# Expert gates computed transposed, with each tile's gate weights brought by a DMA

**Profiler page.** How to read it: one execution, slowest core, us unless ns; L and a number is a source line. 1 busy time by engine, 2 the same in 40 slices (tenths; PEclk the granted TensorE clock), 3 DMA queues, 4 the chain that set the end, 5 groups by cost and what they waited for, 6 DMA issues and landing times.

```text
span 187.4 us, 3343 instructions
## 1 busy us (share of the span) xinstructions
PE 156.2 (83%) x785; PEld 107.7 (57%) x785; DVE 126.0 (67%) x447; ACT 81.1 (43%) x294; POOL 123.2 (66%) x111
## 2 busy tenths in 40 slices
PE   7998999978997876755588999789999999889900
PEld 5765765554654454443445766556666777579700
DVE  0389999999999999999666774423444443404960
ACT  2534444444343522255234555535555555400470
POOL 7587555553889888853785787787775555643760
PEclk9999999999999999999789999999999999999995
DMA  4897000000000000113410164645433110118651
GB/s 124 216 419 296 3 2 2 0 0 0 28 23 11 28 28 30 43 50 86 105 36 26 49 164 136 185 127 145 115 102 87 42 42 28 45 42 266 210 152 44
DMA packets 16657, 16.58 MB, mean 88 GB/s; under 512 B 2704, under 2 KB 14480, under 8 KB 16512
## 3 DMA queue, kind: packets, MB, share of 16 engines
q1 hardware_dynamic: 14336, 11.68, 21.0%
q0 software_dynamic: 2304, 4.69, 7.4%
HBM read 9.64 MB, written 6.73 MB: 87 GB/s over the span
## 4 chain that ended last, share of the span: by engine, by line
DVE 35%; PE 26%; issue 14%; SPq 7%; DMA 6%; POOL 6%; ACT 2%; DVEq 1%; POOLq 0%; ACTq 0%
PE bank L686 12%; DVE prod L934 10%; PE bank L698 7%; DVE num L941 7%; PE bank L706 3%; POOL zbuf L461 3%; DMA zin<-zbuf 2%; DVE bank L952 2%; PE bank L530 2%; DVE qk L906 2%; DMA pl<-both 2%; SPq L384 2%; PE bank L678 2%; DVE state_m L919 2%; DVE rden L958 1%
## 5 line engine op out<-in xcount | busy, mean ns | idle before, releaser
L494 POOL DMA_INDIRECT both<-yout,zin x39 | 37.4, 960 | 17.8 <-DVE yout L1182 12.3
L442 POOL TENSOR_TENSOR kv<-v,qk 128x1152 f32<-128x1152 f32 x16 | 34.9, 2180 | 16.3 <-DVE qk L906 16.1
L461 POOL DMA_INDIRECT zbuf<-rows,slot x32 | 31.5, 986 | 14.2 <-issue 7.8
L686 PE MATMUL bank<-w_g,zinT 128*128 x78 | 40.3, 598 | 0.6 <-ACT zinT L855 0.6
L1182 DVE COPY yout<-bank 128x128 f32<-128x128 f32 x39 | 11.3, 291 | 34.7 <-PE bank L698 33.7
L698 PEld LDWEIGHTS bank<-w_l,actT 128*128 128x128 f32 x156 | 23.2, 190 | 19.4 <-issue 16.7
L545 PE MATMUL bank<-kv,C 128*128 128x432 f32 (+1 forms) x96 | 33.6, 486 | 0.0
L698 PE MATMUL bank<-w_l,actT 128*128 x156 | 23.9, 276 | 1.1 <-ACT actT L865 1.1
L545 PEld LDWEIGHTS bank<-kv,C 128*128 128x128 f32 x96 | 17.0, 190 | 12.7 <-issue 12.1
L934 DVE TENSOR_TENSOR prod<-bank,qk 128x432 f32<-128x432 f32 (+1 forms) x48 | 23.7, 548 | 0.0
L860 ACT ACTIVATE gelu<-bank 128x256 f32<-128x256 f32 x39 | 15.0, 384 | 17.5 <-PE bank L686 17.5
(11 more groups left out here) (123 smaller groups left out, 261.6 us busy)
## 6 DMA issues: line engine op xcount, KB each, us to landing
zin<-zbuf SPq DMA_DIRECT2D x39, 65.0 KB, 2.0
w_g<-in_gate_w SPq DMA_DIRECT2D x4, 512.0 KB, 7.3
pl<-both SPq DMA_DIRECT2D x8, 256.0 KB, 4.4
w_l<-in_lin_w SPq DMA_DIRECT2D x1, 1024.0 KB, 10.1
out<-pl SPq DMA_DIRECT2D x8, 128.0 KB, 1.8
both<-yout,zin POOLq DMA_INDIRECT x39, 2.3
zbuf<-pads SPq DMA_DIRECT2D x8, 65.0 KB
xTs<-in_xT SPq DMA_DIRECT2D x1, 512.0 KB, 6.1
```

Source lines behind the costliest of these rows:

```text
L442: pool.tensor_tensor(kv[:, s, :].rearrange("p (h e d) -> p h e d", e=HE, d=HD), a, b, ALU.mult).then_inc(kv_done, 1)
L461: pool.indirect_dma_start(zbuf, bass.IndirectOffsetOnAxis(ap=slot[:, g, r, j:j + 1].bitcast(U32), axis=0), rows[:, GROUP * g + j, r, :], N ...
L494: pool.indirect_dma_start(both, bass.IndirectOffsetOnAxis(ap=zin[:, b, D + 1:D + 2].bitcast(U32), axis=0), yout[:, b, :], None).then_inc(p ...
L686: pe.matmul(gate_ps[b % 2][:, :], zinT[:, b % 2, :], w, start=True, stop=True).then_inc(gate_done, 1)
```

**Old kernel.**

- time, median of 3 runs: 192.01 us (190.67 to 192.03)
- time of the profiled execution: 189.23 us
- its span: 187.4 us
- mean granted TensorE clock: 0.98
- TensorE matmuls, busy: 156.2 us (83%)
- TensorE weight loads, busy: 107.7 us (57%)
- VectorE, busy: 126.0 us (67%)
- GpSimd, busy: 123.2 us (66%)
- ScalarE, busy: 81.1 us (43%)
- moved by DMA: 16.58 MB

**Computes.**

```python
q, k = elu(x @ Wq.T) + 1, elu(x @ Wk.T) + 1
v = x @ Wv.T
# 16 heads of 8; causal sums over the tokens
out = einsum('blhd,blhde->blhe', q, cumsum(einsum('blhd,blhe->blhde', k, v), axis=1))
norm = clip(einsum('blhd,blhd->blh', q, cumsum(k, axis=1)), 1e-6, None)
x = layernorm(x + (out / norm[..., None]).reshape(b, l, 128) @ Wo.T)

logits = rmsnorm(x) * router_scale / sqrt(128) @ router_w
# the two largest of 8 experts, softmax weights renormalised, times per_expert_scale -> combine
gate0 = einsum('bld,ehd->bleh', x, gating_w[:, 0])     # 256 hidden values
gate1 = einsum('bld,ehd->bleh', x, gating_w[:, 1])
act = gelu(gate0) * gate1
y = einsum('bleh,ehd,ble->bld', act, linear_w, combine)
x = layernorm(x + y)
```

**Modification.** Gate weights are no longer kept whole in SBUF: SyncE brings the 256 KB of a tile's expert into one of four buffers. In the gate product the weights are now the stationary operand, in four blocks of 128 hidden values, so the gates come out transposed, and `act` goes into the output product without a turn. The row's combine weight, no longer along the partitions there, is multiplied in when the output leaves PSUM. The last group's power on GpSimd stands ahead of two scatters, all of the second table is computed ahead of the first tile, and the third one ends two tiles earlier. The zero rows (pads) are written two experts at a time at tiles 7 to 10. Of the final loads every second one is issued by ScalarE, and TensorE sums six of the eight pairs (before four), GpSimd one (before three). Some matmuls on zeros are moved or added.

```diff
-PE_PAIRS = (3, 5, 6, 7)
-POOL_PAIRS = (1, 2, 4)
+PE_PAIRS = (1, 3, 4, 5, 6, 7)
+POOL_PAIRS = (2,)
+WBUFS = 4
+ABUFS = 4
...
-        w_g = sb("w_g", [P, E, 2 * HID])
+        w_t = sb("w_t", [P, WBUFS, 2 * HID])
...
-            return B[6 + (k % 2 if k >= QUOTA[-2] else 0)][:, 0:D]
+            return B[4 + k % 2][:, 0:D]
...
# SyncE
+            def weights(k):
+                b = k % WBUFS
+                sp.reg_load(expert_at[b], tile_e[0:1, k:k + 1])
+                e = sp.snap(expert_at[b], min_val=0, max_val=E - 1)
+                after(sp, gate_done, k - WBUFS + 1)
+                sp.dma_start(w_t[:, b, :],
+                             gate_w.rearrange("p (e h) -> p e h", e=E)[:, bass.ds(e, 1), :].rearrange("p e h -> p (e h)"))\
+                  .then_inc(wt_loaded[b], 16)
+            def pad(e):
+                sp.reg_load(end, cnt_i[0:1, e:e + 1])
+                at = sp.snap(end, min_val=0, max_val=SPARE - P)
+                sp.dma_start(zbuf[bass.ds(at, P), :], pads[:, e, :]).then_inc(padded, 16)
+            def bring(k):
+                look_up(k)
+                fetch(k)
+            sp.wait_ge(table_done, 1)
+            for k in range(WBUFS):
+                weights(k)
+            for g in range(2):
+                sp.wait_ge(scattered[g], 16 * K * GROUP)
+            for k in range(QUOTA[1]):
+                bring(k)
+            for k in range(TILES):
+                if k + WBUFS in QUOTA[1:PHASES]:
+                    sp.wait_ge(table_done, QUOTA.index(k + WBUFS) + 1)
+                if k + WBUFS < TILES:
+                    weights(k + WBUFS)
+                if k == 1:
+                    sp.wait_ge(table_done, 2)
+                    sp.wait_ge(scattered[2], 16 * K * GROUP)
+                if 1 <= k < 8:
+                    bring(QUOTA[1] + k - 1)
+                if k == 7:
+                    sp.wait_ge(cnt_done, 1)
+                    sp.wait_ge(pads_done, 1)
+                    sp.dma_start(zbuf[SPARE:, :].rearrange("(b p) r -> p b r", p=P), pads[:, E:, :]).then_inc(padded, 16)
+                if 7 <= k < 11:
+                    pad(2 * (k - 7))
+                    pad(2 * (k - 7) + 1)
+                if k == 11:
+                    bring(BUFS)
+                if k == 12:
+                    sp.wait_ge(table_done, 3)
+                    sp.wait_ge(padded, 16 * (E + 1))
+                    sp.wait_ge(scattered[3], 16 * K * GROUP)
+                    bring(BUFS + 1)
+                if k >= 12 and k + 6 < TILES:
+                    bring(k + 6)
...
-            for g in range(PAIRS):
+            for g in range(0, PAIRS, 2):
                 a = K * g * PAIR * P
...
# GpSimd
             scatter(last - 1, (2,))
             roots(last)
+            pool.wait_ge(dlog_done, GROUPS)
+            pool.tensor_tensor(R1["elog"][:, :], const("euler"), R1["dlog"][:, :], ALU.pow).then_inc(elog_done, 1)
             scatter(last - 1, (3,))
+            scatter(last)
...
# TensorE
+                if is_last(g) and m < GROUP + 1:
+                    keep_warm(6 if m == GROUP else 4, B[1])
...
-                pe.matmul(gate_ps[b % 2][:, :], zinT[:, b % 2, :], w, start=True, stop=True).then_inc(gate_done, 1)
+                for h in range(2 * HB):
+                    mm = pe.matmul(gate_ps[b % 2][:, h * P:(h + 1) * P], w_t[:, k % WBUFS, h * P:(h + 1) * P],
+                                   zinT[:, b % 2, :], start=True, stop=True)
+                mm.then_inc(gate_done, 1)
...
-                    mm = pe.matmul(yout_ps(k), actT[:, b % 2, h, :],
+                    mm = pe.matmul(yout_ps(k), act[:, k % ABUFS, h * P:(h + 1) * P],
                                    w_l[:, bass.ds(e * (HB * D) + h * D, D)], start=(h == 0), stop=(h == HB - 1))
...
-            tiles(pe, (0, turn_in), (1, gates), (3, output), (2, turn_act), beside=beside)
+            tiles(pe, (0, turn_in), (1, gates), (3, output), beside=beside)
...
# ScalarE
-            tiles(ac, (0, copy_zinT), (1, gelu_gate), (2, copy_actT), beside=beside)
+            tiles(ac, (0, copy_zinT), (1, gelu_gate), beside=beside)
+            for b in range(BUFS):
+                ac.wait_ge(placed[b], 16 * ((TILES - b + BUFS - 1) // BUFS))
+            for g in range(1, PAIRS, 2):
+                a = K * g * PAIR * P
+                ac.dma_start(pl[:, g * PAIR:(g + 1) * PAIR, :, :].rearrange("p c k d -> p c (k d)"),
...
# VectorE
-                        for i in range(3):
+                        for i in range(6):
                             table(1, i)
...
-                ve.scalar_tensor_tensor(out=act[:, b % 2, :], in0=gelu[:, b % 2, :], scalar=zin[:, b, D:D + 1],
-                                        in1=gate_ps[b % 2][:, HID:2 * HID], op0=ALU.mult, op1=ALU.mult)\
+                after(ve, yp_done, k - ABUFS + 1)
+                ve.tensor_tensor(act[:, k % ABUFS, :], gelu[:, b % 2, :], gate_ps[b % 2][:, HID:2 * HID], ALU.mult)\
                   .then_inc(act_done, 1)
...
-                ve.tensor_copy(yout[:, b, :], yout_ps(k)).then_inc(yout_done, 1)
+                ve.tensor_scalar(yout[:, b, :], yout_ps(k), zin[:, b, D:D + 1], None, ALU.mult).then_inc(yout_done, 1)
```

More of the change, by code:

```diff
@@ L22 @@
 PAIRS = CHUNKS // PAIR
-PE_PAIRS = (3, 5, 6, 7)
-POOL_PAIRS = (1, 2, 4)
+PE_PAIRS = (1, 3, 4, 5, 6, 7)
+POOL_PAIRS = (2,)
+SUM_BANKS = (0, 1, 2, 3, 5, 6)
 V_PAIR = PAIRS - 1
@@ L43 @@
 CUM0 = 4
-POW_AT, ROWS_AT = 0, 0
 NSPARE = TILES - FULL
@@ L174, in build @@
         gelu = sb("gelu", [P, 2, HID])
-        act = sb("act", [P, 2, HID])
-        actT = sb("actT", [P, 2, HB, P])
+        act = sb("act", [P, ABUFS, HID])
         yout = sb("yout", [P, BUFS, D])
@@ L196, in build @@
         rank_ps = [B[7 if g == GROUPS - 1 else 0][:, 3 * D:3 * D + (GROUP + 1) * E] for g in range(GROUPS)]
-        sum_ps = {g: B[i][:, 0:PAIR * D] for i, g in enumerate(PE_PAIRS)}
-        gate_ps, zinT_ps, actT_ps = B[0:2], B[2:4], B[4:6]
+        sum_ps = {g: B[i][:, 0:PAIR * D] for i, g in zip(SUM_BANKS, PE_PAIRS)}
+        gate_ps, zinT_ps = B[0:2], B[2:4]
         w_loaded = sem("w_loaded")
@@ L203, in build @@
         wr_loaded = sem("wr_loaded")
-        wg_loaded = [sem(f"wg_loaded{i}") for i in range(GROUP)]
+        wt_loaded = [sem(f"wt_loaded{i}") for i in range(WBUFS)]
         wl_loaded = sem("wl_loaded")
@@ L261, in build @@
         act_done = sem("act_done")
-        actTp_done = sem("actTp_done")
-        actT_done = sem("actT_done")
         yp_done = sem("yp_done")
@@ L356, in _ @@
             load(GROUP, GROUP, 2 * GROUP)
[L357 to L362, removed]
+            load(GROUP + 1, 2 * GROUP, CHUNKS)
             sp.dma_start(w_l[:, :], lin_w).then_inc(wl_loaded, 16)
@@ L375, in fetch @@
                 sp.dma_start(zin[:, b, :], zbuf[bass.ds(at, P), :]).then_inc(zin_loaded[b], 16)
[L377 to L392, removed]
-                    sp.wait_ge(padded, 16 * (E + 1))
[L394 to L402, removed]
@@ L403, in _ @@
-            fetch_phase(0)
-            fetch_phase(1)
-            fetch_phase(2)
+            expert_at = [sp.alloc_register(f"tile_expert{b}") for b in range(WBUFS)]
+            def weights(k):
[6 more added lines that the diff above has]
+                  .then_inc(wt_loaded[b], 16)
@@ new lines, in _ @@
+            end = sp.alloc_register("rows_end")
+            def pad(e):
[10 more added lines that the diff above has]
+                sp.wait_ge(scattered[g], 16 * K * GROUP)
@@ L680, in gates @@
             def gates(k, b):
-                e = expert_of(k)
-                w = w_g[:, bass.ds(e, 1), :].rearrange("p e h -> p (e h)")
                 pe.wait_ge(zinT_done, k + 1)
+                pe.wait_ge(wt_loaded[k % WBUFS], 16 * (k // WBUFS + 1))
                 after(pe, act_done, k - 1)
-                pe.matmul(gate_ps[b % 2][:, :], zinT[:, b % 2, :], w, start=True, stop=True).then_inc(gate_done, 1)
+                for h in range(2 * HB):
+                    mm = pe.matmul(gate_ps[b % 2][:, h * P:(h + 1) * P], w_t[:, k % WBUFS, h * P:(h + 1) * P],
+                                   zinT[:, b % 2, :], start=True, stop=True)
+                mm.then_inc(gate_done, 1)
                 if k + 1 < TILES:
@@ L691, in output @@
                 e = expert_of(k)
[L692 to L695, removed]
+                pe.wait_ge(act_done, k + 1)
+                after(pe, yout_done, k - 1)
                 for h in range(HB):
-                    mm = pe.matmul(yout_ps(k), actT[:, b % 2, h, :],
+                    mm = pe.matmul(yout_ps(k), act[:, k % ABUFS, h * P:(h + 1) * P],
                                    w_l[:, bass.ds(e * (HB * D) + h * D, D)], start=(h == 0), stop=(h == HB - 1))
                 mm.then_inc(yp_done, 1)
[L702 to L708, removed]
             def beside(k):
@@ L714, in beside @@
                     ranks(last)
-            for i in range(GROUP):
-                pe.wait_ge(wg_loaded[i], 16)
             pe.wait_ge(wl_loaded, 16)
```

(15 more changed lines are left out.)

**Forecast.** TensorE bound the old expert stage; GpSimd's placements and SyncE's issues would limit the gain. 192.0 less 1.0 (tile loop) less 1.5 (end) gave 189.5 us, 8 times in 10 between 183.5 and 196.

**After the run.** Change in run time: +4.9%.

The changed kernel takes 200.16 us (median of 4 runs, 199.67 to 200.33) against 192.02 us of the kernel before measured with it; the ratio is 1.0491, 95% interval 1.0434 to 1.0548. It is slower. The two profiled executions took 199.67 and 189.23 us, so their spans differ by 10.4 us, 2.3 us more than the medians do.

A forecast was written before the change was run, and what follows sets the result against it.

The forecast's parts named there:

- TensorE needs about 1.43 us a tile with transposed gates: Expert stage: four gate products at about 0.9 us cut TensorE's tile from 1.63 us, 39 tiles by some 7.5 us.
- GpSimd's placements, one per 1.26 us, cap what the loop can gain: Tile loop: 38 more placements from 112.93 us end near 161 us, capping the gain at 4.5 us, or 5.5.
- SyncE would need 1.7 us for two transfers of a tile: Tile loop: each register read with its issue takes 0.85 us, so two take no less than the old period.
- the sum on SyncE: Tile loop: 35 weights, 30 rows, 9 pads make 74 issues, 63 us from about 97.5; last output at 166.2 us.
- a look-up might overlap a wait: Tile loop on SyncE: even to 1 us better, drain included, where register look-ups run during waits.
- A shorter drain: End of the tile loop: a shorter drain, counted within the loop's even to 1 us better.
- The tail at 1.5 us: Kernel's end: TensorE takes two VectorE additions (0.43 us), two queues issue the loads; about 1.5 us gained.
- The opposing case: Tile loop: SyncE's 256 KB issues at 1.0 us each put last output 5 us later, kernel 194.5 us; slower 0.30.

**Why the prediction was wrong.**

The main cause: bringing each tile's weights gave SyncE a second register read and a second issue per tile, one after the other with the rows' own, 1.76 us together, and TensorE, which now needs only 1.45 us a tile, waits for weights that are issued too late. Giving the weights a fixed address, with no register read and all bytes still moved, took the kernel from 1.0491 to 1.0022 of the time before; cutting three quarters of the bytes with SyncE's instructions kept left it at 1.0355. With the gates transposed but all weights kept in SBUF the kernel took 182.86 us, 0.9593 of before. The 7.9 us that the fixed address still lacks to that are the bytes in part (with the fixed address and a quarter of the bytes it took 187.44 us); where the rest lies stays open.

Point by point:

- That TensorE needs about 1.43 us a tile with transposed gates, four products costing 0.9 us: right. It measured 1.45 us, the gates 0.89 us. The run with all weights in SBUF shows that this part of the change is worth having.
- That GpSimd's placements, one per 1.26 us, cap what the loop can gain, ending near 161 us: right, but reached only with all weights in SBUF, where the last placement starts at 159.29 us and ends at 160.25 us. The cap itself, 4.5 us, was read too low: it held the end of the last placement against the 165.55 us at which it had started before. From start to start it came 6.3 us earlier.
- That SyncE would need 1.7 us for two transfers of a tile: right in kind; 1.76 us measured.
- The step that failed is the sum on SyncE: 74 issues at 0.85 us, 63 us from the first gate, the last output at 166.2 us and the loop "at even to 1 us better". The copy of the last output ended at 175.48 us, 9.3 us later. Three terms were too small. SyncE waited itself for 4.3 us, which the sum left out: 1.4 us for a gate product and 2.9 us for a scatter, each holding up the weights behind it. The 74 issues took from 96.64 to 168.09 us, 71.45 us; less the waits this is 67.15 us, 0.91 us an issue, where 62.9 us were counted: 4.25 us of price. And from the last issue to the last output 7.4 us passed where 5.7 us were foreseen: the last gate product started 4.1 us after the issue (3 us had been taken for the landing, a figure for which no row stood), and its output was copied 3.3 us after that (2.7 us foreseen). That is 1.7 us more. The first issue came 0.9 us earlier than assumed and gave that much back.
- The prediction also set its own sum aside: the sum came out 0.9 us late, and the forecast went below it because a look-up might overlap a wait. From 104 to 168 us SyncE waited for nothing, so there was no wait to overlap. And it held the 1.7 us against the old period of 1.63 us a tile and not against the 1.43 us that TensorE would need.
- A shorter drain, that is less time behind the last gate product, as a gain: right in sign, small. From the start of the last gate product its output was copied after 3.30 us instead of 4.59. But the last three copies ended at 173.91, 174.50 and 175.48 us, closer together than the 1.26 us that GpSimd needs for a placement, so the last placement began 1.2 us behind the last copy, where it had been 0.3 us. Of 1.3 us gained 0.3 were left.
- The tail at 1.5 us: right in sign, half in size. From the first final load to the end it took 18.50 us instead of 19.23.
- The opposing case, SyncE setting the pace at about 194.5 us, named the right engine. Its reason, that issues of 256 KB would take longer, was wrong: one takes a median of 0.33 us in the trace, as those of 65 KB do.

The clock is not the cause. It was granted at 0.68 from 120 to 130 us, after TensorE had stood idle for 3.25 us, and at the lower level, 1.2 GHz, a gate product took 2.05 us instead of 1.13. But SyncE waited for nobody in that time, so no weights were issued later for it, and by 133.48 us the gate product stood right behind the landing of its weights again. And the four runs of the changed kernel with a mean granted clock of 0.95, 0.95, 0.972 and 0.971 took 199.67, 200.13, 200.33 and 200.19 us.

**What to carry to other kernels.**

Before an engine's work is replaced by transfers, count the instructions that the issuing engine executes per tile (register reads, address arithmetic, issues) and its own waits in program order, and hold that sum against the faster period, not the old one. An issuing engine shows no busy time, and the chain names the engine that waits for it: a matmul with "issue" in front of it is a reason to look at that engine's timeline. A queue that works in order turns a wait for one thing into a wait for all that stands behind it: here SyncE's 2.9 us for a scatter were followed by 2.21 us in which TensorE stood without weights.

**What the runs showed of the hardware.**

- An issue's time on SyncE did not depend on the bytes: a median of 0.33 us for 65 KB of rows, for 256 KB and, in the run with a quarter of the bytes, for 64 KB of weights. With a fixed address it was 0.42 us, again the same for 256 KB and 64 KB. A register read from SBUF took a median of 0.27 us. Of the 0.88 us from one look-up with its issue to the next, the issue itself is thus 0.33 us.
- The Trainium skill, DMA: Bandwidth & Descriptors, section Issuing engines are not separate DMA queues, says that issuing from several engines saves only the time it takes to initiate a transfer, "which is usually small relative to the DMA itself". For a single one the trace agrees: 0.88 us with its look-up against 3.6 us to landing. But here the transfers overlapped, one started every 1.8 us and landing after 3.6 us, while SyncE's issues followed one another, and so it was the issues that set the pace.
- In the run with the fixed address, moving 251 to 270 GB/s with the DMA engines 0.82 to 0.87 busy did not slow TensorE's 1.45 us a tile.
